# A fused mix and feed-forward kernel: order of the first loads, another warm-up, weight blocks moved among the tiles

## What was changed

The assignments are issued on ScalarE's queue with the first loads, ahead of the centroids and of tile 1's x. The two gathers of tile 0's weights go on two queues. The warm-up multiplies 128 x 512 in the rounded float type instead of 128 x 128 in float32, and one such product follows the last of the bias. GpSimd makes the one-hot ahead of its first lower part. ScalarE issues tiles 3 and 4 one or two operations later. Behind which tile a block of the weight is loaded: B11 5 instead of 4, B21 6 as before, B12 9 instead of 8, B22 10 instead of 9.

```diff
+WARM_BETWEEN = (0, 0, 0, 1)
...
+        def gather(eng, i, h, subject):
+            eng.dma_start(mix_w[h * C:(h + 1) * C, i, h * D:(h + 1) * D],
+                          cond_w[bass.ds(subject, 1), :, :].rearrange("a c d -> (a c) d")).then_inc(mix_w_loaded[i], 16)
...
             sp.wait_ge(subj_loaded, 16)
-            subjects_at = subjects_of(0, 2)
-            load_mix_w(0, subjects_at[0])
-            load_mix_w(1, subjects_at[1])
+
+            gather(sp, 0, 0, subjects_at_places(mybir.EngineType.SP, 0, 1)[0])
+            load_mix_w(1, subjects_of(1, 1)[1])
...
-                if i == 4:
+                if i == 5:
                     load_w(sp, "B11")
                 if i == 6:
                     sp.wait_ge(assign_ready, 1)
                     load_w(sp, "B21")
-                if i == 8:
+                if i == 9:
                     load_w(sp, "B12")
-                if i == 9:
+                if i == 10:
                     sp.wait_ge(bias_spread, 4)
                     load_w(sp, "B22")
...
-            lower(pool, 0, y_lo_even)
             pool.wait_ge(assign_loaded, 16)
             pool.tensor_scalar(one_hot_assign[:, :], assign_i[:, :], number[:, 0:1], None, ALU.is_equal).then_inc(assign_ready, 1)
+            lower(pool, 0, y_lo_even)
...
             act.dma_start(x_tile(0)[:, T // 2:T], x_rows[0:P, T // 2:T]).then_inc(x_loaded[0], 16)
+            act.dma_start(assign_i[:, :], assignments[0, :].partition_broadcast(K)).then_inc(assign_loaded, 16)
+            act.dma_start(cent_raw, centroids.rearrange("p c k -> p (c k)")).then_inc(cent_loaded, 16)
             load_x(act, 1)
-            act.dma_start(cent_raw, centroids.rearrange("p c k -> p (c k)")).then_inc(cent_loaded, 16)
...
+            act.wait_ge(subj_loaded, 16)
+            gather(act, 0, 1, subjects_at_places(mybir.EngineType.Activation, 1, 1)[0])
             bias_from_psum(0)
 
             load_x(act, 2)
             bias_from_psum(1)
-            load_x(act, 3)
             bias_from_psum(2)
             bias_from_psum(3)
-            load_x(act, 4)
+            load_x(act, 3)
             act.wait_ge(cent_loaded, 16)
             act.activation(cent_parts[:, :, 0, :], cent_raw.rearrange("p (c k) -> p c k", k=K), ACT.Copy).then_inc(cent_hi_ready, 1)
-            act.dma_start(assign_i[:, :], assignments[0, :].partition_broadcast(K)).then_inc(assign_loaded, 16)
+            load_x(act, 4)
...
-            for _ in range(WARM_UP):
-                pe.matmul(ps_score[:, 0:P], ones_rows[:, :].bitcast(F32), ones_rows[:, :].bitcast(F32), start=True, stop=True)
+            def keep_busy(times):
+
+                for _ in range(times):
+                    pe.matmul(mix_banks[1][0][:, :], ones_rows[:, :], ones_rows[:, :].unsqueeze(1).to_broadcast([P, BANK // P, P]),
+                              start=True, stop=True)
+
+            keep_busy(WARM_UP)
             for q in range(4):
                 spread_bias(q)
+                keep_busy(WARM_BETWEEN[q])
```

More of the change, by code:

```diff
@@ L279, in load_w, with subjects_at_places @@
             eng.dma_start(w_raw[name][:, :, :], source.rearrange("(c p) o -> p c o", p=P)).then_inc(w_loaded[name], 16)
+        def subjects_at_places(engine, first, count):
+            _, values = nc.values_load_multi_w_load_instructions(
+                subj_i[0:1, first:first + count], engines=[engine], min_val=0, max_val=S - 1,
+                skip_runtime_bounds_check_because="subjects are indices of the table")
+            return values
+        def gather(eng, i, h, subject):
+            eng.dma_start(mix_w[h * C:(h + 1) * C, i, h * D:(h + 1) * D],
+                          cond_w[bass.ds(subject, 1), :, :].rearrange("a c d -> (a c) d")).then_inc(mix_w_loaded[i], 16)
         @block.sync
@@ L283, in subjects_of @@
             def subjects_of(first, tiles):
-                _, values = nc.values_load_multi_w_load_instructions(
-                    subj_i[0:1, first * PER:(first + tiles) * PER], engines=[mybir.EngineType.SP], min_val=0, max_val=S - 1,
-                    skip_runtime_bounds_check_because="subjects are indices of the table")
+                values = subjects_at_places(mybir.EngineType.SP, first * PER, tiles * PER)
                 return {first + n: values[n * PER:(n + 1) * PER] for n in range(tiles)}
@@ L290, in load_mix_w @@
                 for h, subject in enumerate(of_tile):
-                    sp.dma_start(mix_w[h * C:(h + 1) * C, i, h * D:(h + 1) * D],
-                                 cond_w[bass.ds(subject, 1), :, :].rearrange("a c d -> (a c) d")).then_inc(mix_w_loaded[i], 16)
+                    gather(sp, i, h, subject)
             sp.dma_start(subj_i[:, :], subjects[0, :].partition_broadcast(K)).then_inc(subj_loaded, 16)
```

## The program it belongs to

```python
w = weights[subjects]; b = biases[subjects]           # table of 32
y = jnp.einsum('bct,bcd->bdt', x, w) + transpose(b)   # the mix
flat = y.reshape(-1, 1024)                            # 2048 x 1024
dots = softmax(flat @ centroids.T / 0.1)              # 64 clusters
hits = dots > 0.01
query_sel = any(hits, axis=1); cluster_sel = any(hits, axis=0)
row_sel = cluster_sel[assignments]
dense = flat @ weight.T + bias                        # 2048 x 1024 x 1024, float32
out = x + where(query_sel[:, None] & row_sel[None, :], dense, 0)
```

## Baseline

| what | value |
|---|---|
| median of 3 runs | 225.24 us (224.94 to 225.33) |
| the profiled execution | 225.35 us, its span 223.6 us |
| TensorE busy | 216.2 us, 97% |
| VectorE busy | 166.5 us, 74% |
| GpSimd busy | 124.2 us, 56% |
| ScalarE busy | 65.9 us, 29% |
| HBM read and written | 22.57 MB and 8.39 MB |
| granted TensorE clock over the span, mean | 0.991 |

### One profiled run, no edit

How to read it: one execution, slowest core, us unless ns; L and a number is a source line. 1 busy time by engine, 2 the same in 40 slices (tenths; PEclk the granted TensorE clock), 3 DMA queues, 4 the chain that set the end, 5 groups by cost and what they waited for, 6 DMA issues and landing times.

```text
span 223.6 us, 3196 instructions
## 1 busy us (share of the span) xinstructions
PE 216.2 (97%) x1164; PEld 185.8 (83%) x1164; DVE 166.5 (74%) x224; ACT 65.9 (29%) x100; POOL 124.2 (56%) x91
## 2 busy tenths in 40 slices
PE   8899998999999999999999999999999999999993
PEld 7699997898888988898778888888888888888882
DVE  7177999997659528985479599958986588569574
ACT  2434573552011016144236222222222222222100
POOL 1049335300000000508894999989997997997424
PEclk9699999999999999999999999999999999999999
DMA  5996999920000000010202101994485247126703
GB/s 174 359 271 209 390 346 386 367 95 0 0 0 1 3 0 0 0 36 14 94 3 91 49 0 47 310 292 153 142 269 203 78 150 272 63 63 226 248 29 141
DMA packets 17182, 31.15 MB, mean 139 GB/s; under 512 B 4176, under 2 KB 4432, under 8 KB 17168
## 3 DMA queue, kind: packets, MB, share of 16 engines
q1 hardware_dynamic: 15552, 27.28, 36.1%
q10 hardware_dynamic: 1616, 3.69, 4.8%
HBM read 22.57 MB, written 8.39 MB: 138 GB/s over the span
## 4 chain that ended last, share of the span: by engine, by line
PE 84%; DMA 4%; DVE 3%; POOL 3%; SPq 3%; issue 2%; ACT 0%; DVEq 0%
PE bank L1104 51%; PE bank L1089 20%; PE bank L1020 7%; PE ps_score_t L1039 4%; DMA mix_w<-cond_w_dram 4%; POOL one_hot_assign L497 2%; SPq L291 1%; DVE bias_rows L728 1%; POOL y_lo L440 1%; PE ps_score L1050 1%; SPq L274 1%; PE ps_score L1104 1%; DVE y_all L736 1%; DVE mix_w L715 1%; ACT y_hi L581 0%
## 5 line engine op out<-in xcount | busy, mean ns | idle before, releaser
L440 POOL TENSOR_TENSOR y_lo<-y_all,y_hi 128x1024 fp32r<-128x1024 f32 x7 | 17.1, 2441 | 76.1 <-ACT y_hi L581 76.1
L464 POOL TENSOR_TENSOR y_lo<-y_all,y_hi 128x512 fp32r<-128x512 f32 x32 | 46.1, 1445 | 10.5 <-ACT y_hi L678 10.2
L678 ACT ACTIVATE y_hi<-y_all 128x512 fp32r<-128x512 f32 x32 | 20.2, 632 | 63.3 <-PE bank L1104 59.8
L1104 PE MATMUL bank<-t_hi,y_hi 128*128 128x512 f32 x96 | 37.5, 390 | 0.0
L1104 PE MATMUL bank<-t_lo,y_hi 128*128 128x512 f32 x96 | 37.3, 389 | 0.0
L1104 PE MATMUL bank<-t_hi,y_lo 128*128 128x512 f32 x96 | 37.3, 389 | 0.0
L1020 PE MATMUL bank<-mix_w,y_all 128*128 128x128 f32 x256 | 32.9, 286 | 2.0 <-DMA mix_w<-cond_w_dram 1.2
L1020 PEld LDWEIGHTS bank<-mix_w,y_all 128*128 128x128 f32 x256 | 31.5, 200 | 2.9 <-DMA mix_w<-cond_w_dram 1.5
L581 ACT ACTIVATE y_hi<-y_all 128x1024 fp32r<-128x1024 f32 x16 | 17.0, 1060 | 40.1 <-DVE y_all L736 22.0
L1104 PE MATMUL bank<-B_hi,y_hi 128*128 128x512 f32 (+1 forms) x72 | 27.8, 387 | 0.0
L1104 PE MATMUL bank<-B_lo,y_hi 128*128 128x512 f32 (+1 forms) x72 | 27.6, 383 | 0.0
(11 more groups left out here) (112 smaller groups left out, 380.1 us busy)
## 6 DMA issues: line engine op xcount, KB each, us to landing
out_dram<-y_all SPq DMA_DIRECT2D x25, 256.0 KB, 2.8
y_all<-x_dram SPq DMA_DIRECT2D x11, 512.0 KB, 8.9
y_all<-x_dram SPq DMA_DIRECT2D x18, 256.0 KB, 3.3
b_raw<-ffn_w_dram SPq DMA_DIRECT2D x4, 1024.0 KB, 7.5
y_all<-x_dram ACTq DMA_DIRECT2D x4, 512.0 KB, 4.9
more<-x_dram SPq DMA_DIRECT2D x7, 256.0 KB, 3.2
x_parked<-x_dram SPq DMA_DIRECT2D x4, 256.0 KB, 4.6
mix_w<-x_dram SPq DMA_DIRECT2D x3, 256.0 KB, 3.2
```

Of the source, the lines that this page charges most:

```text
L440: eng.tensor_tensor(y_lo[i // 2 % 2][:, k, :, :], y_all[:, i, :, :], y_hi[i // 2 % 2][:, k, :, :].bitcast(F32), ALU.subtract).then_inc(sig ...
L464: pool.tensor_tensor(lo, left_source(product), hi.bitcast(F32), ALU.subtract).then_inc(left_lo, 1)
L678: act.activation(left_parts(product)[0], left_source(product), ACT.Copy).then_inc(left_hi, 1)
L1104: mm = pe.matmul(bank[:, columns], a[:, c, :], b[:, c, columns], start=(c == 0 and m == 0), stop=(c == HC - 1 and m == 2))
```

## Timing with the edit

Slower: a run takes 0.91% more time than it did.

The changed kernel takes 227.55 us (median of 7, 226.77 to 227.85) against 225.33 us for the kernel before, timed with it (224.94 to 226.06). The ratio is 1.0091, with a 95% interval of 1.007 to 1.0111: 0.9% slower. (Ratios here are worked out from the fast executions of both kernels and need not be the quotient of the two medians.) The profiled execution took 227.85 us, its span is 226.1 us (223.6 us before). TensorE is busy for 216.9 us (216.2 us before), so the added 2.5 us are mostly idle time.

What follows compares the result with a forecast made beforehand. TensorE was taken to bound the kernel; 1.5 us from the clock and the 0.98 us tile 9 wait made 2.5 us together, capped at 2.3 us by VectorE's slack and taken as 2.1 us: 223.1 us, range 222.0 to 224.8 us.

Steps and rivals of the forecast that it cites:

- from 39 us on TensorE alone sets the pace: From about 39 us the chain of waits is almost wholly TensorE's own work; an earlier start is kept to the end.
- assignments and centroids, 0.5 MB ahead of tile 1's x: Early loads: these may eat some of the gain, so 2.1 us was taken where 2.3 us was allowed.
- The prediction's own case against the change: 0.5 MB and the one-hot delay tile 1 and first scores by 1 us; kernel ends at 226.2 us; chance of slower 0.10.
- The clock: Mixes of tiles 0 and 1: wider warm-up keeps the clock high at 7.8 us, first scores about 1.5 us earlier.
- The wait for tile 9's weights: TensorE at 35.12 us: wait of 0.98 us should go with assignments early and a weight block moved behind tile 9.
- VectorE's slack at the scores of tiles 8 and 9: VectorE's lower part of tile 9 ends 0.8 us before the scores at 46.98 us, allowing 2.3 us in all.

## Looking back

### Why the prediction was wrong

It forecast 223.1 us (222.0 to 224.8 us), and 227.55 us came, 0.9% slower than before where 1% faster was forecast. The kernel was read rightly in one thing: from 39 us on TensorE alone sets the pace, and what happens ahead of that is kept to the end, here a loss.

**Main cause.** The 0.25 MB of assignments, issued early on ScalarE's queue, make the gathers of tile 0's weights land 2.3 us later, and without these TensorE cannot begin its first mix (tile 0's product with its gathered weights). The two gathers of 16 KB are issued at 3.9 and 4.6 us in both kernels; they landed at 7.2 and 7.7 us before, and at 9.5 and 10.0 us after, and the first mix began at 7.81 and 10.10 us. The prediction had let assignments and centroids, 0.5 MB ahead of tile 1's x, eat 0.2 us or so of a gain, and looked for the harm at tile 1. Moving the assignments ahead, with nothing else of the change, put the first mix at 9.71 us instead of 7.81 us and made the kernel slower by 0.75% (0.41 to 1.09%), where the full change makes it 0.91% slower. Moving them back in the changed kernel, centroids left early, put the first mix at 7.80 us and the span at the 223.6 us of before; by the medians, 226.33 us and a ratio of 1.0035 (0.9992 to 1.0077), it is open whether all of the loss went. In the seven profiled kernels with this early transfer, or one of its size in its place, no packet of SyncE's queue, which has gathers, was served between 5 and 7 us, and the DMA moved 115 to 193 GB/s from 5 to 6 us; in the three without one it moved 365 to 406 GB/s, and 127 to 150 such packets were served between 6 and 7 us. The prediction's own case against the change, 226.2 us by 1 us of delay, named these bytes but another way (through tile 1's x and GpSimd's one-hot) and less than half the size, and had a chance of 0.10.

The size is more than bytes: 0.25 MB at the mean 366 GB/s of the kernel before from 5 to 7 us is 0.7 us, and the first mix lost 1.6 to 2.3 us. Why the DMA engines slow down there, and why the gathers land so late, stays open. Reading 64 different rows in place of one row 64 times left 184 GB/s and 9.45 us; 128 partitions of 2 KB in place of 64 of 4 KB left 115 GB/s and 9.62 us. So neither the repeated read nor the 64 partitions alone is needed, but each of these transfers kept the other property, and one with neither was not run. The low rate is not all of it: in five of the seven kernels with an early transfer the rate from 6 to 7 us was 293 to 346 GB/s, and still no packet of SyncE's queue was served in it.

**The gathers on two queues** neither helped nor hurt much: put back on one queue in the changed kernel, the first mix came 0.36 us earlier and the kernel took 226.89 us; done alone in the kernel before, the kernel took 225.42 us, not slower. The Trainium skill, DMA: Bandwidth & Descriptors, Issuing engines are not separate DMA queues, states that transfers of all issuers run on the same 16 engines and that spreading them saves only the time to issue. The trace agrees: a transfer on ScalarE's queue made a gather of SyncE's queue land 5.6 us behind its issue instead of 3.3 us.

**The clock.** The prediction expected a clock still high at 7.8 us, worth 1.5 us. That step failed twice. First, with the wider warm-up and a first mix at 7.80 us (the changed kernel with its assignments late), the granted clock was 0.50 from 8 to 11 us, as with the old one. With both gathers on one queue in the changed kernel and a first mix near 9.8 us, the new warm-up gave 226.89 us and the old one 226.97 us. In one profile, of the kernel before with one gather on ScalarE and the old warm-up, the mix that began at 8.19 us did run at the full clock, 11 multiplications per microsecond; so a high clock at that point can occur, does not need the new warm-up, and is not secured by it. What decides it in an execution stays open, and each of these places is one execution. Second, a high clock would have gained next to nothing. The prediction had the first scores held by VectorE's lower part of tile 1, and let them follow the first mixes; the kernel before has a short wait between, which it passed over:

```profile
13.41 3.96 PE L1020 MATMUL bank<-mix_w,y_all 128*128 128x128 f32 x32 [0.22 <-DMA mix_w<-cond_w_dram]
```

Tiles 2 and 3 cannot begin before 13.41 us, when tile 2's weights are there, and take 3.96 us, to 17.37 us; so the first scores, at 17.56 us, can come at most 0.2 us earlier however fast tiles 0 and 1 are. The profile with the full clock shows it: tiles 0 and 1 took 3.81 us instead of 5.38 us, TensorE then waited 1.90 us for tile 2's weights, and the first scores began at 17.72 us. In the changed kernel with late assignments it was tile 3's weights that TensorE waited for, until 15.78 us, and the first scores began at 17.59 us. The later start costs more clock, too: tiles 0 and 1 take 6.40 us in the changed kernel and 5.38 us before.

**The wait for tile 9's weights**, 0.98 us of idle TensorE at 35 us, went, as forecast, and was worth at most 0.2 us, not 1 us: in the changed kernel with late assignments it was gone, and the first big product began at 39.09 us, where it began at 39.10 us before. The prediction looked up VectorE's slack at the scores of tiles 8 and 9 (0.8 us), but the first big product stands before these, and needs the second half of B11's low part. VectorE had it ready near 39.0 us, and TensorE began at 39.1 us: that slack was 0.1 us, and the rows were in the trace of before. In the changed kernel it came out as an idle time of 1.19 us. It is not VectorE's plain load either: GpSimd's subtraction for another block began 0.15 us ahead of VectorE's, which then took 3.41 us instead of 1.21 us (and 3.39 us in the kernel before). With GpSimd's moved behind it, in the changed kernel with gathers on one queue, both of VectorE's took 2.35 us together, the idle time was gone, and the kernel took 225.43 us instead of 226.89 us. The Trainium skill, SBUF — State Buffer, SBUF: two separate sides, states that these engines take a shared pair of ports for whole instructions, and whoever starts first blocks the other. The traces agree in both orders: GpSimd, first, ended at 40.37 us, and VectorE's operation, 1.2 us of work, ended about 1.1 us behind it; with VectorE first, its two ended at 39.55 us, and GpSimd's, 2.49 us of work, at 41.84 us.

So of the 2.5 us summed up, the 1.5 us of the clock did not come and had a wait behind it that would have taken all but 0.2 us, the 1 us of the tile 9 wait was held by a second limit but for 0.2 us, and a loss that was priced at some tenths came on top with about 2.5 us.

### What to carry to other kernels

Before a transfer is moved ahead, list what else is in flight at that moment on every queue, and look for small transfers that the first work waits for: here 0.25 MB on one queue, moved alone, cost 1.9 us to 16 KB gathers on another. A gain counted early must be followed through the next wait for a load: 1.5 us of faster mixes would have ended at weights that land at 13.4 us. When a wait is to be removed, look up every operand of the next instructions, since the chain of waits names only the limit that ended last, and the next one may stand 0.1 us behind it. Where two engines that slow each other down meet, the order in which they start is worth a look: one added wait won 1.5 us here.

### What the runs showed of the hardware

- A queue with small packets got none through for 2 us, from 5 to 7 us, beside the other queue's transfers: these had 168 packets in 2 us in the changed kernel, at 95% of the engines' time, against 270 before. It was so at a low rate (199 GB/s from 6 to 7 us in the changed kernel) and at a higher one (338 GB/s with both gathers on SyncE's queue); before the change it was so from 5 to 6 us only, at 406 GB/s. In the kernel with the assignments back in their old place, the slow stretch stands later instead, 183 GB/s from 13 to 14 us, as before the change (183 to 184 GB/s from 12 to 14 us).
- The granted clock reads 1.00 at the start of every profile; in the changed kernel the pace there says half of that. Nine products of 512 columns took 4.21 us, 0.47 us each, where the first big product's follow at 0.23 us. In the profile of the kernel with GpSimd's half moved, it read 1.00 from 10 to 14 us with 6 or 7 products per microsecond, the count that goes with 0.50 elsewhere, and 11 with 1.00. The Trainium skill, TensorE: Matmul & The Clock Gate, What's actually happening, has 1.2 GHz as the state at rest, which agrees with the pace. Early in a profile, the pace is the better witness.
- GpSimd and VectorE, each subtracting 128 x 1,024: whoever came second took longer, VectorE 3.41 us instead of 1.21 us, GpSimd 3.34 us instead of 2.49 us.
